# Scaling and shifting the second normalised token tile of each batch on ScalarE instead of VectorE

## What was changed

The `tr` step of the second token tile (t = 1) of each batch, for both layer norms, is read out by ScalarE with `activation(Identity, scale, bias)`, that of the first tile (t = 0) still by VectorE. The semaphore that tells of `h_t` is split into one per tile, and the steps that read `h_t` wait for the tiles that they need. The order of the steps is the same.

```diff
@@ -239,7 +239,7 @@
         veps_ready = sem("veps_ready")
         rstd_ready = sem("rstd_ready")
         xn_ready = sem("xn_ready")
-        h_ready = [sem("h1_ready"), sem("h2_ready")]
+        h_ready = [[sem(f"h{which}_ready{t}") for t in range(NT)] for which in (1, 2)]
         raw_ready = sem("raw_ready")
         v_ready = sem("v_ready")
         rsin_ready = sem("rsin_ready")
@@ -290,7 +290,7 @@
             if kind == "modt":
                 return mod_ready, 2 * (n + 1)
             if kind == "tr":
-                return h_ready[entry[1] - 1], NT * entry[2] + entry[3] + 1
+                return h_ready[entry[1] - 1][entry[3]], entry[2] + 1
             if kind == "qk":
                 return (raw_ready, n + 1) if CHUNK[entry[2]] is not None else (v_ready, NH * (entry[1] + 1))
             if kind == "mt":
@@ -477,7 +477,19 @@
             for e in SCHEDULE:
                 if e[0] in GEN_KINDS:
                     bank, full, n2 = gen(e)
-                if e[0] == "mods" and e[1] < 2:
+                if e[0] == "tr" and e[3] == 1:
+                    _, which, b, t = e
+                    act.wait_ge(full, n2 + 1)
+                    act.wait_ge(mod_ready, 2 * which)
+                    if which == 1 and b >= 1:
+                        act.wait_ge(v_ready, 2 * b)
+                    if which == 2 and b >= 1:
+                        act.wait_ge(a_ready, NTH[("up", b - 1, t, 1)] + 1)
+                    for c in range(KC):
+                        ins = nc.scalar.activation(h_t[which - 1][:, c, P:2 * P], bank[:, c * P:(c + 1) * P], ACT.Identity,
+                                                   bias=shift_sb[:, which - 1, c, b:b + 1], scale=scale_sb[:, which - 1, c, b:b + 1])
+                    ins.then_inc(h_ready[which - 1][1], 1)
+                elif e[0] == "mods" and e[1] < 2:
                     act.wait_ge(full, n2 + 1)
                     nc.scalar.copy(modrow[:, e[1]], bank[0:64, :]).then_inc(mod_row, 1)
                 elif e[0] == "qk":
@@ -623,7 +635,7 @@
 
                     nc.vector.tensor_scalar(xn[:, k], x_sb[:, b, t], mv[:, k, 0:1], rstd[:, k:k + 1],
                                             ALU.subtract, ALU.mult).then_inc(xn_ready, 1)
-                elif e[0] == "tr":
+                elif e[0] == "tr" and e[3] == 0:
                     _, which, b, t = e
                     dve.wait_ge(full, n2 + 1)
                     dve.wait_ge(mod_ready, 2 * which)
@@ -632,10 +644,10 @@
                     if which == 2 and b >= 1:
                         dve.wait_ge(a_ready, NTH[("up", b - 1, t, 1)] + 1)
                     for c in range(KC):
-                        ins = nc.vector.tensor_scalar(h_t[which - 1][:, c, t * P:(t + 1) * P], bank[:, c * P:(c + 1) * P],
+                        ins = nc.vector.tensor_scalar(h_t[which - 1][:, c, 0:P], bank[:, c * P:(c + 1) * P],
                                                       scale_sb[:, which - 1, c, b:b + 1], shift_sb[:, which - 1, c, b:b + 1],
                                                       ALU.mult, ALU.add)
-                    ins.then_inc(h_ready[which - 1], 1)
+                    ins.then_inc(h_ready[which - 1][0], 1)
                 elif e[0] == "qk":
                     n = NTH[e]
                     w = 2 * S if CHUNK[e[2]] is not None else S
@@ -783,7 +795,9 @@
                     last.then_inc(full, 1)
                 elif e[0] == "qk":
                     _, b, i = e
-                    pe.wait_ge(h_ready[0], NT * b + (1 if CHUNK[i] == 0 else NT))
+                    pe.wait_ge(h_ready[0][0], b + 1)
+                    if CHUNK[i] != 0:
+                        pe.wait_ge(h_ready[0][1], b + 1)
                     h1 = h_t[0]
                     if CHUNK[i] is not None:
                         pe.wait_ge(got["wq"], 16)
@@ -886,7 +900,7 @@
                     last.then_inc(full, 1)
                 elif e[0] == "up":
                     _, b, t, i = e
-                    pe.wait_ge(h_ready[1], NT * b + t + 1)
+                    pe.wait_ge(h_ready[1][t], b + 1)
                     pe.wait_ge(got["w12"], 16)
                     for s in range(2):
                         for m in range(2):
```

## What the kernel has to compute

```python
mod = (_silu(L0_c) @ L0_wmod).reshape(L0_c.shape[0], 6, 1, -1)
sa, ca, ga, sb, cb, gb = (mod[:, 0], mod[:, 1], mod[:, 2], mod[:, 3], mod[:, 4], mod[:, 5])
ga = (2 * (ga >= 0) - 1) * jnp.maximum(jnp.abs(ga), 0.25)
gb = (2 * (gb >= 0) - 1) * jnp.maximum(jnp.abs(gb), 0.25)
h = _layernorm(x, axis=-1) * (1 + ca) + sa
x = x + ga * attn(h, Wq, Wk, Wv, Wo)      # 32 query heads, 8 key heads, rotary, causal softmax
h = _layernorm(x, axis=-1) * (1 + cb) + sb
x1, x2 = split(h @ w12.T + b12)
x = x + gb * ((silu(x1) * x2) @ w3.T + b3)
```

## The kernel as it stood

| | before |
|---|---|
| median of 3 runs | 322.83 us (321.88 to 325.0) |
| profiled execution, its own time | 323.69 us |
| span of its trace | 322.0 us |
| TensorE busy | 259.7 us (81%) |
| VectorE busy | 232.6 us (72%) |
| ScalarE busy | 127.5 us (40%) |
| GpSimd busy | 121.9 us (38%) |
| mean granted TensorE clock | 0.931 |

### One profiled run, no edit

The page is one execution under the profiler, slowest core; times in us unless marked ns, Lnnn a source line. Parts: engine busy times, 40 slices in busy tenths (PEclk is TensorE's granted clock), DMA queues, the critical chain, the costliest instruction groups (busy, mean ns, idle before and its releaser), DMA issues.

```text
span 322.0 us, 4927 instructions
## 1 busy us (share of the span) xinstructions
PE 259.7 (81%) x1816; PEld 184.9 (57%) x1816; DVE 232.6 (72%) x443; ACT 127.5 (40%) x197; POOL 121.9 (38%) x94
## 2 busy tenths in 40 slices
PE   0797197877699798998889989969788898846894
PEld 0294036742138698963478986716568672435892
DVE  6355248988989999758999994399996418896322
ACT  1013103236851023599511328993200799320120
POOL 6024113567620434248416332391413227015303
PEclk9999669875879799999999999999968999989999
DMA  6995979890270014315302061080020000001001
GB/s 212 404 387 190 113 93 351 343 156 15 53 96 2 0 39 71 44 38 75 57 0 90 14 107 41 6 121 9 23 78 5 0 3 34 1 12 53 2 0 66
DMA packets 19359, 27.42 MB, mean 85 GB/s; under 512 B 3328, under 2 KB 12672, under 8 KB 18824
## 3 DMA queue, kind: packets, MB, share of 16 engines
q1 hardware_dynamic: 19336, 27.11, 34.6%
HBM read 16.93 MB, written 2.11 MB: 59 GB/s over the span
## 4 chain that ended last, share of the span: by engine, by line
DVE 31%; PE 30%; issue 16%; ACT 9%; POOL 8%; DMA 3%; SPq 1%; POOLq 0%; DVEq 0%; ACTq 0%
PE gen_ps L895 11%; DVE z_sb L704 6%; DVE mx L672 4%; ACT probs L528 4%; PE gen_ps L793 4%; PE gen_ps L766 3%; DVE shuf L649 3%; PE pv_ps L874 2%; PE sc_ps L852 2%; DVE o_sb L708 2%; PE sc_ps L827 2%; DMA q_st<-pieces 2%; DMA wmod_sb<-in_wmod 2%; DVE z_sb L706 2%; DVE o_lo L714 2%
## 5 line engine op out<-in xcount | busy, mean ns | idle before, releaser
L895 PE MATMUL gen_ps<-h_t,wmod_sb 128*128 128x128 f32 x512 | 62.2, 282 | 2.7 <-issue 1.8
L895 PEld LDWEIGHTS gen_ps<-h_t,wmod_sb 128*128 128x128 f32 x512 | 60.7, 198 | 5.7 <-DVE a_t L742 2.8
L528 ACT ACTIVATE probs<-sc_ps 128x1024 f32<-128x1024 f32 x48 | 46.2, 1022 | 11.6 <-PE sc_ps L852 8.3
L455 POOL TENSOR_SCALAR_AFFINE_SELECT probs<-probs 128x2048 f32<-128x2048 f32 x16 | 32.5, 2031 | 37.0 <-ACT probs L528 37.0
L672 DVE TENSOR_REDUCE mx<-sc_ps 128x4 f32<-128x640 f32 (+7 forms) x48 | 44.6, 949 | 0.2
L742 DVE SCALAR_TENSOR_TENSOR a_t<-gen_ps,b_sb,act_s 128x128 f32<-128x128 f32 x32 | 9.7, 346 | 31.2 <-ACT act_s L569 31.1
L793 PE MATMUL gen_ps<-h_t,wq_sb 128*128 128x128 f32 x256 | 30.3, 277 | 2.2 <-DVE gated L733 1.1
L441 POOL TENSOR_TENSOR raw<-raw,rope_sb 128x512 f32<-128x512 f32 (+1 forms) x12 | 15.1, 1261 | 43.5 <-DVE shuf L649 43.4
L569 ACT ACTIVATE act_s<-gen_ps,b_sb 128x128 f32<-128x128 f32 x32 | 10.0, 364 | 52.8 <-PE gen_ps L895 52.7
L793 PEld LDWEIGHTS gen_ps<-h_t,wq_sb 128*128 128x128 f32 x256 | 29.2, 192 | 2.7 <-DVE h_t L635 1.3
L823 PE MATMUL sc_ps<-diag_sb 128*128 128x64 bf16 (+2 forms) x88 | 18.8, 216 | 13.6 <-DVE mx L672 11.8
(11 more groups left out here) (87 smaller groups left out, 484.2 us busy)
## 6 DMA issues: line engine op xcount, KB each, us to landing
wmod_sb<-in_wmod SPq DMA_DIRECT2D x12, 512.0 KB, 11.9
q_st<-pieces SPq DMA_DIRECT2D x24, 128.0 KB, 4.6
wmod_sb<-pieces SPq DMA_DIRECT2D x24, 128.0 KB, 4.6
x_sb<-in_x SPq DMA_DIRECT2D x4, 512.0 KB, 10.6
wmod_sb<-in_w SPq DMA_DIRECT2D x1, 2048.0 KB, 15.4
gate_sb<-gate_dram SPq DMA_DIRECT2D x8, 256.0 KB, 3.6
out<-x_sb SPq DMA_DIRECT2D x8, 256.0 KB, 2.8
k_st<-pieces SPq DMA_DIRECT2D x24, 64.0 KB, 2.8
```

The lines of the kernel that those rows point to most:

```text
L455: nc.gpsimd.affine_select(out=v, in_=v, compare_op=ALU.is_ge, fill=0.0, base=0, pattern=[[0, NJ * G], [1, P]], channel_multiplier=-1).then ...
L528: nc.scalar.activation(probs[:, n % 3, j:j + 2], sc_ps[:, j:j + 2], ACT.Exp, scale=DH ** -0.5).then_inc(exp_done, 1)
L895: last = nc.tensor.matmul(bank[:, s * S + m * P:s * S + (m + 1) * P], w12_sb[:, k, col:col + P], h_t[1][:, k, t * P:(t + 1) * P], start=(k ...
```

## On the chip

Change in run time: +1.6%.

The kernel got slower: 328.37 us median (327.56 to 330.43, 4 executions) against 323.91 us, a ratio of 1.0161, 95% interval 1.0115 to 1.0208. Timed once more, later, the ratio was 1.0084 (1.0037 to 1.0132), median 326.87 us against 324.38 us.

The account below looks back on a forecast made before the run. It took the chain to bound the kernel, with a whole second tile on it only at 147.81 us. From 322.8 us, +1.0 us there and -0.5 us elsewhere gave 323.3 us, range 319.5 to 326.0.

Parts of the forecast that it names:

- Which stretch bounds: Fourth batch's first layer norm, 147.81 us: claimed the one place where the chain holds a whole second tile, 1.36 us on VectorE.
- the path through it: At 147.58 us: the tile enters ScalarE's 5.66 us of exponentials, delaying them 1.4 us, then the copy and second normalisation.
- Its size: Same stretch: 1.4 us delay less 0.4 us ScalarE idle time, so +1.0 us; the 0.5 us won before is lost.
- The third batch's tile: First batches: TensorE has a projection to run in between, so the second tile's scaling ends no wait; no cost counted.
- The 0.5 us of gain elsewhere: Outside the 147.81 us stretch: VectorE is free earlier for its maxima, allowed as 0.5 us of gain.
- The tile on ScalarE: Each moved tile of four instructions: 1.3 to 1.45 us on ScalarE, from 364 ns for a similar instruction with a bias.
- Faster by 7 to 8 us: VectorE bounds more places, 1.36 us returns in five or six of eight tiles: 315 to 316 us; over 1% faster 0.20.
- New table loads: ScalarE's new function forces table loads of 1.28 us each between existing ones; no own chance, slower by over 1% 0.17.

## Review

### Why the prediction was wrong

**Main cause.** ScalarE works through its queue in order, and two of the eight moved tiles stand there ahead of work that the chain waits for: that of the fourth batch's first layer norm between exponentials, that of the third batch's between exponentials and the copies of the attention product. With only these two moved the kernel was slower by a ratio of 1.0082 (1.0034 to 1.0130); with the other six moved and these two left on VectorE it was 0.9994 (0.9963 to 1.0025). With all eight moved but these two put behind the copies in ScalarE's queue, the same work on every engine, it was 0.9900 (0.9828 to 0.9971) and, timed again, 0.9970 (0.9920 to 1.0020), against 1.0161 and 1.0084 for the change. What costs is the place, not the amount of work; whether the later place beats the kernel before stays open, since the second timing's median was 325.06 us against 323.96 us. Of the two, the traces put the loss at the fourth batch's tile: the delay, and behind it products at the lower TensorE clock, took 2.2 us. The clock shows over whole executions too: the median granted clock (the share of TensorE's full clock that it got, mean of an execution) was 0.923 for the change and 0.925 with the two tiles alone, and 0.931 for the kernel before and for the one with the other six.

**Which stretch bounds (right), and the path through it (right in its first half).** The prediction picked the fourth batch's tile, at 148 us, as the one place where a second tile lies whole on the chain, and said that on ScalarE it would push back exponentials, then a copy, then a normalisation. The trace of the change has the exponentials pushed back: from the first exponential to the second query tile's normalisation it took 13.34 us instead of 11.16. But from them the chain runs through TensorE, a score product, eight products, more exponentials and 24 products, and VectorE's last wait before the normalisation, 0.24 us, was for those products and not for the copy.

**Its size (the step that failed).** It was put at +1.0 us, with nothing for the clock. With that tile alone moved the stretch grew by 0.83 us. That is near, in part by luck: ScalarE had 1.07 us of idle time in two gaps there, where the prediction counted 0.43, and the copy came only 0.61 us later; and VectorE lost time in a wait that was not foreseen, 0.56 us for a different copy. In the change the stretch grew by 2.18 us, and by 2.28 and 2.17 us in two more traces that have both tiles moved. In all three TensorE's wait for the exponential rose from 0.43 us to 1.79 or 1.80 us and the eight products behind it ran at the lower clock, 1.94 us instead of 1.07 (granted 0.59 between 156.9 and 159.6 us). The prediction counted the delay and no clock.

**The third batch's tile (failed, its cost open).** "TensorE likewise has a projection to run in between" was taken from the feed-forward tiles and carried over. At 95 us there is none: the tile goes in behind the last exponentials, the two copies follow, and VectorE waits 0.79 us for the second. From exponentials to normalisation it took 5.21 and 5.20 us in two traces of the change, 4.58 us before. That is not all the tile's doing: where the clock had stayed up it took 5.54 us with the tile on VectorE and 5.21 us with it on ScalarE. Behind the copies it took 4.72 and 4.29 us. No kernel moved this tile alone, so its share of the loss, and whether it has a part in the clock falling 55 us later, stay open.

**The 0.5 us of gain elsewhere (failed).** VectorE did have its 1.36 us back, and did nothing of use with it. Near 131 us it came to its next layer norm 1.28 us earlier relative to the work around it, waited 0.74 us for silu, and by 139 us the kernel was where the old order had been; silu comes after TensorE's 3.57 us of products, which had not moved. Its waits for silu grew from 31.1 to 36.3 us in all. The kernel with the six tiles outside the two places above moved had a ratio of 0.9994.

**The tile on ScalarE (mis-sized).** Put at 1.3 to 1.45 us from silu's 364 ns, it took 1.51 us: 460 ns for one instruction. Silu here has a per-partition bias only, the new instruction a per-partition scale as well. The Trainium skill, "ScalarE: Activation LUTs", section "What ACT_TABLE_LOAD costs", states that each per-partition operand adds about 93 ns; the trace agrees, 460 - 364 = 96 ns. The delay in the queue is this time, and the 0.1 us above the estimate is small beside what the clock took.

**The rivals.** Faster by 7 to 8 us, had VectorE been the bound at most tiles: not so, since 9.7 us less work on it gave nothing. New table loads: none, 20 loads of 1.28 us before and after. The Trainium skill, "ScalarE: Activation LUTs", section "Table sets: the hidden batching unit", states that identity is in every set; the trace agrees.

**What these steps leave over.** The 2.18 us at the fourth batch's tile are 0.7% of the time, inside the interval of the second timing of the change (0.84%, 0.37 to 1.32). The first timing's 1.6% (1.15 to 2.08) is more, from four executions. The 322.8 us that the prediction's sum started from became 323.91 us with a fourth execution, 1.1 us that is no effect of the change. In the traces the remainder lies at 13 us, ahead of the change, and in stretches of lower clock, at 66 or at 109 to 115 us, in amounts that differ from one execution to the next. Whether the change makes such spells of low clock more likely is open.

### What to carry to other kernels

A tile moved to an engine that is 40% busy is not free: it takes a place in that engine's order, and what counts is the next instruction behind it there. Look in the timeline for a place where the receiving engine waits for something later than the tile's data (here 2 to 4 us behind the copies) rather than keeping the schedule's order; and ask of each moved piece, one by one, whether anything waits for it, since a stage that looks alike may have no other work to hide it. When a delay falls on TensorE, add what the clock may take behind the wait.

### What the runs showed of the hardware

The same wait of TensorE had two outcomes. After 1.79 us of idleness the products ran at the full 2.4 GHz (1.07 us for eight) in the kernel with one tile moved, and after 1.79 or 1.80 us at mostly 1.2 GHz (1.94 us) in the two traces of the change and in that of the two tiles alone. What tells them apart was not found: in all four the clock had been at 1.00 from 120 us to the wait, and TensorE did the same work just before it; they differ in which other tiles are on ScalarE, the third batch's, some 55 us earlier, among them. There is one trace of the first kind, so that this tile decides it is not shown. The cost of a delay on this chain was thus 0.83 us or 2.2 us.

A change of ScalarE's function table cost the 1.28 us of the load and no more at this place: in the change it began at 149.39 us, 0.02 us after the copy before it had ended, and the first exponential followed it at 150.68 us.
